# Moving one 128x8 subtraction of a recurrent step from VectorE to GpSimd

**Trace summary.** How to read it: one execution, slowest core, us unless ns; L and a number is a source line. 1 busy time by engine, 2 the same in 40 slices (tenths; PEclk the granted TensorE clock), 3 DMA queues, 4 the chain that set the end, 5 groups by cost and what they waited for, 6 DMA issues and landing times.

```text
span 2258.0 us, 162741 instructions
## 1 busy us (share of the span) xinstructions
PE 2064.0 (91%) x62504; PEld 1955.2 (87%) x62504; DVE 2058.4 (91%) x17923; ACT 1298.7 (58%) x8721; POOL 333.7 (15%) x785
## 2 busy tenths in 40 slices
PE   8999999999999999999999999999999999999987
PEld 8888888888888888888888888888888888888886
DVE  8999899999999999999999999999999999999988
ACT  5555555555555555555555555555555555555554
POOL 3111111111111111111111111111111111111110
PEclk9999999999999999999999999999999999999995
DMA  1000000000000000000000000000000000000000
GB/s 55 23 23 14 23 17 20 23 14 23 23 14 23 14 23 23 13 23 23 14 23 14 23 23 14 23 21 16 23 14 23 23 14 23 18 18 23 14 18 13
DMA packets 20724, 45.68 MB, mean 20 GB/s; under 512 B 2608, under 2 KB 2608, under 8 KB 20016
## 3 DMA queue, kind: packets, MB, share of 16 engines
q1 hardware_dynamic: 19584, 35.66, 4.7%
q10 hardware_dynamic: 432, 0.02, 0.0%
HBM read 18.89 MB, written 16.78 MB: 16 GB/s over the span
## 4 chain that ended last, share of the span: by engine, by line
DVE 46%; PE 39%; ACT 8%; issue 7%; DMA 0%; POOLq 0%; DVEq 0%
PE set_bank L339 38%; DVE aux_bank L534 20%; DVE aux_bank L524 15%; ACT aux_bank L409 8%; DVE aux_s L534 4%; DVE hist L471 4%; DVE hist L477 4%; PE in_bank L293 1%; PE set_bank L302 0%; DMA wz_whole<-wz_dram 0%; DVE wz_rest L454 0%; DVE wh_rest L454 0%; DVE zpart L500 0%; DVE wz_part L459 0%; DVE xpart L466 0%
## 5 line engine op out<-in xcount | busy, mean ns | idle before, releaser
L339 PE MATMUL set_bank<-hist,wh_part 128*128 128x24 bf16 x49152 | 1405.4, 173 | 173.4 <-DVE hist L477 163.7
L339 PEld LDWEIGHTS set_bank<-hist,wh_part 128*128 128x128 bf16 x49152 | 1306.6, 96 | 270.2 <-DVE hist L477 262.4
L409 ACT ACTIVATE aux_bank<-aux_bank 128x8 f32<-128x8 f32 x3072 | 497.8, 162 | 894.4 <-DVE aux_bank L524 894.3
L524 DVE TENSOR_REDUCE aux_bank<-set_bank 128x8 f32<-128x24 f32 x3072 | 588.7, 192 | 180.6 <-PE set_bank L339 147.9
L293 PE MATMUL in_bank<-xpart,wz_part 128*128 128x128 bf16 x9072 | 677.0, 218 | 0.0
L477 DVE TENSOR_TENSOR hist<-hist 128x8 f32<-128x8 f32 x4092 | 616.0, 162 | 0.0
L534 DVE TENSOR_TENSOR_SCAN aux_bank<-aux_bank,zu 128x16 f32<-128x16 f32 x3072 | 594.8, 194 | 1.7
L471 DVE TENSOR_TENSOR hist<-hist 128x8 f32<-128x8 f32 x4092 | 575.6, 161 | 0.0
L415 ACT ACTIVATE hist<-aux_bank 128x8 f32<-128x8 f32 x3072 | 539.3, 176 | 51.8
L293 PEld LDWEIGHTS in_bank<-xpart,wz_part 128*128 128x128 bf16 x9072 | 522.6, 96 | 0.0
L248 POOL TENSOR_TENSOR zpart<-zpart 128x128 f32<-128x128 f32 x504 | 201.8, 400 | 883.7 <-DVE zu L481 878.7
(11 more groups left out here) (31 smaller groups left out, 67.1 us busy)
## 6 DMA issues: line engine op xcount, KB each, us to landing
xpart<-x_dram SPq DMA_DIRECT2D x64, 256.0 KB, 2.7
y_dram<-ybuf SPq DMA_DIRECT2D x64, 256.0 KB, 2.2
wz_whole<-wz_dram SPq DMA_DIRECT2D x4, 256.0 KB, 4.7
wh_whole<-wh_dram SPq DMA_DIRECT2D x4, 256.0 KB, 5.9
alpha_s<-alpha_dram ACTq DMA_DIRECT2D x1, 2.0 KB, 4.0
hist<-h_dram ACTq DMA_DIRECT2D x1, 16.0 KB, 4.4
bias_s<-bias_dram ACTq DMA_DIRECT2D x1, 2.0 KB, 4.7
```

The source lines that it names most:

```text
L339: mm = pe.matmul(part_sets(j), w_block("h", w, j, k), upper(hist[:, before, :, cols(k)]), start=False, stop=(i == FINAL[j]), skip_group_ch ...
L409: nc.scalar.activation(gate_pairs(j)[:, 1::2], aux[j][:, SUM_AT:SUM_AT + B], ACT.Sigmoid)\
L524: dve.tensor_reduce(aux[j][:, SUM_AT:SUM_AT + B], part_sets(j).rearrange("p a c -> p c a"), AX.X, ALU.add).then_inc(pre_sum[j], 1)
```

**Starting point.**

- median of 3 runs: 2258.95 us
- span of the profiled execution: 2258.0 us
- granted TensorE clock, mean: 0.980
- PE busy: 2064.0 us (91%)
- VectorE (DVE) busy: 2058.4 us (91%)
- ScalarE (ACT) busy: 1298.7 us (58%)
- GpSimd (POOL) busy: 333.7 us (15%)
- chain that ended last: DVE 46%, PE 39%, ACT 8%, issue 7%

**Computes.**

```python
Wh, Wz = W[:, :D], W[:, D:]
leak = 1.0 - alpha

def step(h, z_t):
    gate = sigmoid(h @ Wh.T + z_t @ Wz.T + b)
    h_new = tanh(h * leak + gate * z_t)
    return h_new, h_new

_, hs = scan(step, h_t, swapaxes(z, 0, 1))     # z is x: (8, 1024, 512) fp32
return x + swapaxes(hs, 0, 1)
```

**Modification.** The third part of chunk 0 (128x8) of each new h is computed by GpSimd instead of VectorE. GpSimd waits for the second part (`h_rest[0]`) at the head of each step, does the same subtraction and raises the same semaphore (`h_split[0]`), on which TensorE waits. The instruction is taken out of VectorE's list; the other three chunks stay there. GpSimd's other work comes behind it in each step.

```diff
@@ block.gpsimd
+            def third_part_of_first(slot, count):
+
+                pool.wait_ge(h_rest[0], count)
+                rest = hist[:, slot, 1, cols(0)]
+                pool.tensor_tensor(hist[:, slot, 2, cols(0)], rest, upper(rest), ALU.subtract)\
+                    .then_inc(h_split[0], 1)
+
             def emit(t, dmas, last):
                 for s_body in range(BODY):
                     parity, s = divmod(s_body, BLK)
                     now = t + s_body
                     q, r = divmod(s, PIECE)
+                    if not (last and s_body == BODY - 1):
+                        third_part_of_first(s_body, now + 1)
                     if last and s_body == BODY - 1:
                         for j in chunks:
@@ block.vector
                     mix(2, slot, now)
                     rest(0)
                     mix(3, slot, now)
-                    third(0)
                     rest(1)
                     rest(2)
                     third(1)
```

**Forecast.** It took each 2.15 us step as bound by PE's passes, VectorE and ScalarE in turn, then the split of h. 0.15 + 0.19 + 0.07 = 0.41 us, 0.16 more than before, over 1023 steps +164 us: 2423 us (2345 to 2500).

**Outcome.** New time over old: 1.0368, so slower.

| | before | after |
|---|---|---|
| median (runs) | 2257.64 us (4) | 2341.1 us (4; 2339.68 to 2342.92) |
| ratio to before | | 1.0368, 95% interval 1.0355 to 1.0382 |
| span of the profiled execution | 2258.0 us | 2337.8 us |
| PE busy | 2064.0 us | 2058.8 us |
| VectorE busy | 2058.4 us | 2050.0 us |

The account below looks back on a forecast made before the run.

Parts of the forecast that it names:

- The instruction is on the path: PE waits for the third part of chunk 0 in every step: 163.7 of 173.4 us idle, 0.16 us a step.
- Start of GpSimd: Wake-up of GpSimd by VectorE before its chunk 0 subtraction: 0.15 us, after 0.13 us seen at another GpSimd instruction.
- Length of the subtraction: GpSimd's 128x8 subtraction for chunk 0: estimated 0.19 us, from 195 ns least and 258 median during set-up.
- From the third part to TensorE: Hand-over from the end of GpSimd's subtraction to PE's first matmul: 0.07 us.
- The way before: In the kernel before, from the end of chunk 0's second part to PE's start: 0.25 us.
- VectorE's relief buys nothing: Taking 0.17 us per step off VectorE saves no time, as its queue overlaps instructions 0.1 us apart.
- GpSimd's own work does not block: GpSimd's other work of 0.40 or 0.46 us starts after the split and ends before the next one.
- Slack of chunks 1 to 3: Their third parts are off the path, having slack behind 12 matmuls of chunk 0 (0.34 us).

**Why the prediction was wrong in size and right in sign.**

The prediction gave 2423 us (2345 to 2500); measured were 2341.1 us against 2257.64, ratio 1.0368 (1.0355 to 1.0382), just below the range. The cause of the slowdown: the third part of chunk 0 is the last thing TensorE waits for in each step, and the way from the second part of chunk 0 to the first matmul grew from 281 to 373 ns on the mean, by 92 ns a step, while 14.6 ns a step came back elsewhere. GpSimd's longer instruction is 67 of the 92 ns, 25 of them from a collision with VectorE, and its later start is 27. The forecast had 160 ns a step, and the step that failed most is the start of GpSimd's instruction.

**The instruction is on the path: right.** TensorE's idle time in front of the recurrent matmuls grew from 173.4 to 262.7 us, and its releaser is now GpSimd's subtraction. With GpSimd's subtraction done twice the kernel took 2508.74 us, 167.6 us more than with one: what is put into that place is paid for in nearly every step. The exception is the last step of each loop body of 32, where TensorE's branch comes between: there the change cost 22 instead of 107 ns (medians).

**Start of GpSimd, the step that failed most.** The prediction put 0.15 us between the end of VectorE's second part and the start of GpSimd's subtraction; measured were 79 ns. It had taken 0.13 us from another GpSimd instruction, a 128x128 split behind VectorE's leak product, and rounded it up. In the trace a separate semaphore instruction stands ahead of that split and takes the wait, while the subtraction carries its wait itself. The number of things waited for does not tell the two apart: GpSimd's addition of x to h, which mostly waits for the leak product alone, but also in a separate instruction, then starts 144 ns after it in the median. That the separate instruction costs the difference fits these numbers; no run tried it alone. A relay through GpSimd with no arithmetic, added to the kernel before, shows how little the crossing is: GpSimd's semaphore instruction started 36 ns after VectorE's end, and the whole detour cost 50 ns in the median step. The kernel took 61 us more, of which 10 us were longer branches of TensorE at the end of the loop body.

**Length of the subtraction: low.** Forecast 0.19 us, measured 0.223 on the mean, as 198 ns in 335 steps and 235 ns in 688; VectorE needed 0.156. This is the largest term of the loss, 67 of 92 ns. A part is a collision that the forecast did not have: GpSimd starts 245 ns after the second part of chunk 0 starts, and VectorE's next subtraction (second part of chunk 1) at 248 to 252 ns. In the steps where GpSimd's takes 198 ns, VectorE's takes 212 in the median; in those where GpSimd's takes 235, VectorE's takes 167. When VectorE's next subtraction started at 328 ns instead, once through one more wait and once by exchanging its second parts of chunks 1 and 2, GpSimd's took 198 ns in nearly every step (202 at the most) and the first matmul came 35 to 37 ns earlier in the median. Weighted with the 67% of long ones the collision costs 25 ns a step. The Trainium skill, "SBUF — State Buffer", Who interferes with whom, states that a VectorE instruction with two SBUF inputs contends with a GpSimd instruction that reads SBUF. By that rule, the traces agree on who collides: both are of these kinds. It calls the port pair that the two share an exclusive lock; here the one that loses is only 37 to 45 ns longer, beside a winner of 167 or 198 ns, and the measurement decides.

**From the third part to TensorE: right.** 0.07 us forecast, 70 ns measured, 73 before the change.

**The way before: read too short.** 0.25 us from the end of the second part to TensorE was read from one step of the timeline with two decimals; over the steps it is 281 ns on the mean (264 in the median). The mean is above the median mostly by the last step of each loop body: without it, it is 267. Together: forecast 0.41 - 0.25 = 0.16 us, measured 0.373 - 0.281 = 0.092 us. The start was put 71 ns too late, which the subtraction, put 33 ns too short, took back in part by luck, and the way before was read 31 ns too short: 71 - 33 + 31 = 69, the 68 ns between the two sums within rounding.

**VectorE's relief buys nothing: wrong, by 14.6 ns a step.** In an ordinary step it bought next to nothing (the last stretch fell from 862 to 859 ns): with an instruction of the same shape given back to VectorE, whose result nobody uses, the median step stayed at 2250 ns. But in the kernel before VectorE started an instruction late, with nothing seen to hold it, in three fixed steps of each loop body of 32, which were longer by 36, 117 and 236 ns, 12 ns a step on the mean; in the changed kernel these three gaps were gone, and with the given-back instruction they returned in the same steps and the time rose by 13.3 us. That is why the loss is 78 and not 92 ns a step. The gaps go with the length of VectorE's list (646 records a body against 614 in the trace), also where the extra one was only a wait; why they stand where they stand was not tried.

**GpSimd's own work does not block: right.** It stood idle for at least 0.72 us before each subtraction of the loop.

**Slack of chunks 1 to 3: right for the change, but far smaller than it sounded.** The 0.34 us of matmuls of chunk 0 (0.314 in the trace) is not the slack. In the kernel before, the first matmul of chunk 1 starts 99 ns after the third part of chunk 1 has ended, and 57 ns are what it takes when TensorE waits for it: so the slack is 42 ns. With the second parts of chunks 1 and 2 exchanged there, the third part of chunk 1 came 126 ns later and that matmul 84 ns later, which gives the same 42 ns, and the time rose from 2261.05 to 2355.32 us. In the changed kernel TensorE starts later, and the same exchange made its stretch of matmuls only 31 ns longer, against 95 ns in the kernel before.

**What to carry to other kernels.**

An instruction whose end releases the bottleneck engine belongs on the engine that ends it soonest, however busy that engine looks: here the relieved engine at 91% gave back 14.6 ns a step and the path lost 92. Price a move to another engine as start + length + hand-over, with the start taken from an instruction that waits in the same way and the length with the neighbours that will run beside it; then look for what the other engine's next instruction does at that moment. When a run's total goes against a mechanism, compare the median of the undisturbed steps before dropping it: a wait that removed the collision made the kernel slower all the same, by gaps of VectorE and a longer branch of TensorE once in 32 steps.

**What the runs showed of the hardware.**

- Crossing to GpSimd and on to TensorE without arithmetic added 50 ns to the median step: 36 ns to GpSimd's semaphore instruction, 17 for it, 55 to TensorE (57 in the median directly from VectorE). An instruction of GpSimd that carries its wait itself started 79 ns after VectorE's end, one with a separate semaphore instruction ahead of it 133 to 144 ns after (medians by kind).
- GpSimd's 128x8 subtraction takes 198 ns when it does not collide; two in a row start 186 ns apart, and the second brought the first matmul 153 ns later. On VectorE such instructions start some 80 ns apart.
- Who loses the collision goes with a few nanoseconds: where VectorE's subtraction starts between 2 ns before GpSimd's and 4 ns after it, GpSimd's is the long one; from 6 to 10 ns after it VectorE's is, but for four steps; at 5 ns both occur (medians of the two groups: 3 and 7 ns).
- 32 more entries in VectorE's list per loop body brought back three late starts of VectorE, whether the entry was an instruction or a wait.
- TensorE's branch at the end of a loop body takes some 350 to 500 ns or 1.0 to 1.6 us. Of 31 in a trace, 3 were long in the kernel before, 2 in the changed one, 12 with the relay, 25 with the wait added to VectorE (last step of the body 3354 instead of 2571 ns) and none with the instruction added to it (2545). What makes a branch long is open.
